# A conditioned attention and adapter chain over 32 batches on one core: the last five steps of the schedule written in an order of their own

**Profile.** How to read it: one execution, slowest core, us unless ns; L and a number is a source line. 1 busy time by engine, 2 the same in 40 slices (tenths; PEclk the granted TensorE clock), 3 DMA queues, 4 the chain that set the end, 5 groups by cost and what they waited for, 6 DMA issues and landing times.

```text
span 367.9 us, 14851 instructions
## 1 busy us (share of the span) xinstructions
PE 350.4 (95%) x5714; PEld 267.3 (73%) x5714; DVE 280.5 (76%) x422; ACT 282.8 (77%) x597; POOL 257.0 (70%) x291
## 2 busy tenths in 40 slices
PE   4999888999999999999999999999999999999874
PEld 3466657777787787778777777787778877777652
DVE  1579978888888888887878888888888788888521
ACT  1725766898888888888889888888888889867652
POOL 6654679877777787788778777778788877723211
PEclk9999999999999999999999999999999999999898
DMA  7974554465565656554555565565655555332311
GB/s 210 344 297 142 175 168 121 136 194 194 161 193 182 194 178 193 184 186 147 173 170 191 167 181 183 190 197 180 192 179 154 182 163 178 117 117 75 103 59 57
DMA packets 45497, 62.60 MB, mean 170 GB/s; under 512 B 6877, under 2 KB 23771, under 8 KB 45435
## 3 DMA queue, kind: packets, MB, share of 16 engines
q1 hardware_dynamic: 39530, 49.05, 43.7%
q10 hardware_dynamic: 5904, 12.67, 9.2%
HBM read 36.41 MB, written 16.89 MB: 145 GB/s over the span
## 4 chain that ended last, share of the span: by engine, by line
PE 82%; DVE 5%; issue 4%; DMA 3%; POOL 3%; ACT 2%; SPq 0%; ACTq 0%; DVEq 0%; POOLq 0%
PE ps_k L456 16%; PE ps_k L412 15%; PE ps L400 13%; PE ps_g L437 8%; PE ps_f L384 8%; PE ps_g L424 8%; PE ps_h L363 7%; PE ps_g L446 4%; DMA w3s<-w3T 2%; DMA bc<-rows_dram 1%; PE ps_g L389 1%; PE ps_h L368 1%; DVE vt L962 1%; DVE su L993 1%; POOL pb_all L746 1%
## 5 line engine op out<-in xcount | busy, mean ns | idle before, releaser
L766 POOL TENSOR_TENSOR wk<-w3s,bc 128x512 f32<-128x512 f32 x28 | 35.6, 1273 | 50.1 <-ACT pa L575 50.1
L456 PE MATMUL ps_k<-su,wo 128*128 128x256 f32 x256 | 64.3, 393 | 1.1 <-ACT wo L612 1.1
L412 PE MATMUL ps_k<-wk,x 128*128 128x256 f32 x256 | 63.7, 392 | 1.0 <-ACT su L651 1.0
L400 PE MATMUL ps<-x,w 128*128 128x256 f32 x256 | 60.7, 380 | 0.0
L412 PEld LDWEIGHTS ps_k<-wk,x 128*128 128x128 f32 x256 | 46.0, 189 | 16.7 <-issue 11.7
L456 PEld LDWEIGHTS ps_k<-su,wo 128*128 128x128 f32 x256 | 46.2, 190 | 9.4 <-ACT wo L612 1.3
L400 PEld LDWEIGHTS ps<-x,w 128*128 128x128 f32 x256 | 46.3, 190 | 6.1 <-issue 0.8
L740 POOL TENSOR_TENSOR x<-x,yc 128x512 f32<-128x512 f32 x32 | 41.2, 1286 | 13.2 <-DVE yc L941 13.2
L424 PE MATMUL ps_g<-bk,km 128*32 128x64 f32 x2048 | 45.7, 223 | 0.0
L752 POOL TENSOR_TENSOR su<-su,sinv 128x512 f32<-128x512 f32 x32 | 33.5, 1047 | 15.5 <-DVE sinv L982 15.5
L633 ACT ACTIVATE am<-pt,pair 128x512 f32<-128x512 f32 x64 | 42.7, 717 | 1.9 <-DVE pt L987 1.9
(11 more groups left out here) (110 smaller groups left out, 719.7 us busy)
## 6 DMA issues: line engine op xcount, KB each, us to landing
bc<-rows_dram SPq DMA_DIRECT2D x30, 448.0 KB, 3.9
xin<-xT SPq DMA_DIRECT2D x32, 256.0 KB, 2.7
bk<-ct SPq DMA_DIRECT2D x128, 64.0 KB
v_dram<-vt SPq DMA_DIRECT2D x32, 256.0 KB, 2.2
bv<-v_dram SPq DMA_DIRECT2D x128, 64.0 KB, 2.1
outT<-su ACTq DMA_DIRECT2D x32, 256.0 KB, 3.4
su<-wdec ACTq DMA_DIRECT2D x7, 480.0 KB, 5.4
w3s<-w3T SPq DMA_DIRECT2D x1, 768.0 KB, 6.7
```

Of the source, the lines that this page charges most:

```text
L400: mm = pe.matmul(ps_1[:, o * S:(o + 1) * S], w1[:, c, o * P:(o + 1) * P], x1[:, c * S:(c + 1) * S], start=(c == 0), stop=(c == C - 1), ski ...
L412: mm = pe.matmul(ps_k[:, a * D:(a + 1) * D], x2[:, slot, c * S + a * P:c * S + (a + 1) * P], wk[:, par, c, :], start=(c == 0), stop=(c == ...
L456: mm = pe.matmul(ps_o[:, o * S:(o + 1) * S], wo[:, par, c, o * P:(o + 1) * P], ot[:, c * S:(c + 1) * S], start=(c == 0), stop=(c == C - 1) ...
L766: pool.tensor_tensor(wk[:, par, :, :], wks[:, :, :], bc[:, par, R_DK:R_DK + D].unsqueeze(1).to_broadcast([P, C, D]), ALU.mult).then_inc(wk ...
```

**Timings so far.**

| what | value |
|---|---|
| time, median of 3 runs | 368.44 us (367.9 to 372.44) |
| the profiled execution | 369.69 us, its span 367.9 us |
| TensorE busy | 350.4 us, 95% of the span |
| VectorE, ScalarE, GpSimd busy | 76%, 77%, 70% |
| granted TensorE clock, mean | 0.992 |
| the chain that ended last, share of TensorE | 82% |
| store of a batch by ScalarE's queue (256 KB), issue to landing | 3.4 us median over all, 2.1 us median from 330 us on |

**Reference program.**

```python
x = x + L0(x)   # down to 64, relu, up to 256, plus x; scales from cond
x = x + L1(x)   # (x * style) @ W.T * demod + bias, clipped to +-256
# L2: q = k = v = kx, 16 heads of 16; the softmax runs over the heads j of one position
kx = modulated_linear(x, s, k_aff_w, k_aff_b, k_w, k_b).reshape(B, N, H, D)
A = softmax(einsum('bnhd,bnjd->bnhj', kx, kx) / sqrt(D), axis=-1)
out = einsum('bnhj,bnjd->bnhd', A, kx).reshape(B, N, F)
x = x + modulated_linear(out, s, o_aff_w, o_aff_b, o_w, o_b)
# L3: a weight of rank 30, decoded from the condition
U = (mu @ W_dec + b_dec).reshape(B, 257, 30)
x = x + einsum('bsd,bde->bse', x, U[:, :-1] @ V) + U[:, -1] @ V
```

**Patch.** The common step function now covers steps up to 28 only (B - 4). Steps 29 to 33 are replaced on every engine by a list of calls. On TensorE, scores of batch 31 come ahead of the layer 3 output of batch 27, and the attention of batch 31 ahead of layer 3 in of batch 29; on ScalarE `mask_keys(31)` and `mask_probs(31)` move up accordingly. In the last two batches z and x3 are not made by ScalarE and GpSimd: VectorE adds the bias to x2 ahead (`add_bias`) and then makes x3 in one operation for each half, straight from the projection in PSUM. The two projections write into other PSUM tiles (ps_1 and ps_f, ps_o and ps_s), so their halves do not share one, and batch 31 is turned into `sc` instead of `ot`. The last batch's output is added and stored half by half. SyncE issues the stores of batches 27 to 31, which ScalarE did before.

```diff
@@ -162,6 +162,9 @@
         pt_ready, am_ready = sem("pt_ready"), sem("am_ready")
         av_done, on_ready, t_done, ot_ready = sem("av_done"), sem("on_ready"), sem("t_done"), sem("ot_ready")
         o_done, z_ready, x3_ready = sem("o_done"), sem("z_ready"), sem("x3_ready")
+        o_half, x2o_ready, x3_half = sem("o_half"), sem("x2o_ready"), sem("x3_half")
+        l3_half, xo_half = sem("l3_half"), sem("xo_half")
         r_done, rr_ready, l3_done, xo_ready = sem("r_done"), sem("rr_ready"), sem("l3_done"), sem("xo_ready")
 
         def after(eng, s, b, per=1):
@@ -209,7 +212,7 @@
             with eng.Fori(FIRST, LAST - UNROLL + 1, UNROLL) as i:
                 for j in range(UNROLL):
                     step(i + j, (FIRST + j) % UNROLL)
-            for i in range(LAST, B + 2):
+            for i in range(LAST, B - 3):
                 step(i, i % UNROLL)
 
         block = ctx.enter_context(nc.Block())
@@ -281,6 +284,15 @@
                 values_out(b, b % 2)
             values_to_diagonal(B - 1, (B - 1) % 2)
 
+            for b in range(B - 5, B - 1):
+                after(sp, xo_ready, b)
+                sp.dma_start(outT[b].rearrange("p c s -> p (c s)"), xo[b % 2]).then_inc(out_st[b % 2], 16)
+            for c in range(C):
+                sp.wait_ge(*((xo_half, 1) if c == 0 else (xo_ready, B)))
+                sp.dma_start(outT[B - 1][:, c, :], xo[(B - 1) % 2][:, c * S:(c + 1) * S]).then_inc(out_st[(B - 1) % 2], 16)
+            sp.wait_ge(out_st[0], 16 * B // 2)
+            sp.wait_ge(out_st[1], 16 * B // 2 + 16)
         @block.tensor
         def _(pe):
 
@@ -353,11 +365,17 @@
                     after(pe, wd_ready, b)
                     pe.wait_ge(x_in[par], pair_count(b, par))
                     after(pe, hid_ready, b - 1)
+                last = isinstance(b3, int) and b3 >= B - 2
                 if has(b3):
                     after(pe, pb_ready, b3)
-                    after(pe, x3_ready, b3)
+                    if last:
+                        pe.wait_ge(x3_half, b3 - (B - 3))
+                    else:
+                        after(pe, x3_ready, b3)
                     after(pe, rr_ready, b3 - 1)
                 for c in range(C):
+                    if last and c == 1:
+                        after(pe, x3_ready, b3)
                     if has(b):
                         for n in range(HID // 32):
                             mm = pe.matmul(ps_h[32 * n:32 * n + 32, 0:S], wd[:, c, 32 * n:32 * n + 32], xin[:, par, c * S:(c + 1) * S],
@@ -386,10 +404,15 @@
                         if c == C - 1:
                             mm.then_inc(up_done, 1)
                     if has(b3):
-                        mm = pe.matmul(ps_l[:, c * S:(c + 1) * S], vms[LOWP, c * P:(c + 1) * P], rr[LOWP, :],
+                        last = isinstance(b3, int) and b3 == B - 1
+                        if last and c == 1:
+                            after(pe, ot_ready, b3)
+                        mm = pe.matmul((ps_t if last and c == 1 else ps_l)[:, c * S:(c + 1) * S], vms[LOWP, c * P:(c + 1) * P], rr[LOWP, :],
                                        start=True, stop=True, skip_group_check=True)
                         if c == C - 1:
                             mm.then_inc(l3_done, 1)
+                        elif isinstance(b3, int) and b3 == B - 1:
+                            mm.then_inc(l3_half, 1)
 
             def l1(b):
                 after(pe, w1_ready, b)
@@ -447,15 +470,30 @@
                 mm.then_inc(t_done, 1)
 
             def out_proj(b, par):
+                last = isinstance(b, int) and b >= B - 2
                 after(pe, wo_ready, b)
                 after(pe, ot_ready, b)
-                after(pe, z_ready, b - 1)
-                after(pe, kx_ready, last_row(b + 3))
+                if last and b == B - 2:
+                    after(pe, y1_ready, B - 1)
+                    after(pe, x1_ready, B - 1)
+                    outs, turned = (ps_1, ps_f), ot
+                elif last:
+                    after(pe, z_ready, B - 3)
+                    after(pe, kx_ready, B - 1)
+                    after(pe, sd_ready, B - 1)
+                    outs, turned = (ps_o, ps_s), sc
+                else:
+                    after(pe, z_ready, b - 1)
+                    after(pe, kx_ready, last_row(b + 3))
+                    outs, turned = (ps_o, ps_o), ot
                 for o in range(C):
                     for c in range(C):
-                        mm = pe.matmul(ps_o[:, o * S:(o + 1) * S], wo[:, par, c, o * P:(o + 1) * P],
-                                       ot[:, c * S:(c + 1) * S], start=(c == 0), stop=(c == C - 1),
+                        mm = pe.matmul(outs[o][:, o * S:(o + 1) * S], wo[:, par, c, o * P:(o + 1) * P],
+                                       turned[:, c * S:(c + 1) * S], start=(c == 0), stop=(c == C - 1),
                                        skip_group_check=True)
+                    if last and o == 0:
+                        mm.then_inc(o_half, 1)
                 mm.then_inc(o_done, 1)
 
 
@@ -509,8 +547,37 @@
 
             for i in range(-4, 0):
                 fill(i, i % UNROLL)
-            for i in range(0, B + 2):
+            for i in range(0, B - 3):
                 step(i, i % UNROLL)
+            def l3_in(b):
+                down_and_l3_in(B, 0, b, b % 2)
+            def l3_out(b):
+                up_and_l3_out(B, b)
+            l3_in(B - 5)
+            scores(B - 2, (B - 2) % 2)
+            out_proj(B - 4, (B - 4) % 2)
+            attend(B - 3, (B - 3) % 2)
+            scores(B - 1, (B - 1) % 2)
+            l3_out(B - 5)
+            turn(B - 3)
+            l3_in(B - 4)
+            out_proj(B - 3, (B - 3) % 2)
+            attend(B - 2, (B - 2) % 2)
+            l3_out(B - 4)
+            turn(B - 2)
+            attend(B - 1, (B - 1) % 2)
+            l3_in(B - 3)
+            turn(B - 1)
+            out_proj(B - 2, (B - 2) % 2)
+            l3_out(B - 3)
+            l3_in(B - 2)
+            out_proj(B - 1, (B - 1) % 2)
+            l3_out(B - 2)
+            l3_in(B - 1)
+            l3_out(B - 1)
 
         @block.scalar
         def _(act):
@@ -641,8 +708,11 @@
 
             def take_turned(b):
                 after(act, t_done, b)
-                after(act, o_done, b - 1)
-                act.copy(ot, ps_t).then_inc(ot_ready, 1)
+                if isinstance(b, int) and b == B - 1:
+                    after(act, ex_ready, b)
+                else:
+                    after(act, o_done, b - 1)
+                act.copy(sc if isinstance(b, int) and b == B - 1 else ot, ps_t).then_inc(ot_ready, 1)
 
             def z(b, par):
                 after(act, o_done, b)
@@ -722,8 +792,26 @@
 
             steps(act, step)
 
-            for par in range(2):
-                act.wait_ge(out_st[par], 16 * B // 2)
+            r(B - 5, (B - 5) % 2)
+            mask_keys(B - 1)
+            exp(B - 2)
+            z(B - 4, (B - 4) % 2)
+            make_wo(B - 3, (B - 3) % 2)
+            exp(B - 1)
+            take_turned(B - 3)
+            mask_probs(B - 2)
+            r(B - 4, (B - 4) % 2)
+            z(B - 3, (B - 3) % 2)
+            make_wo(B - 2, (B - 2) % 2)
+            mask_probs(B - 1)
+            take_turned(B - 2)
+            r(B - 3, (B - 3) % 2)
+            make_wo(B - 1, (B - 1) % 2)
+            take_turned(B - 1)
+            r(B - 2, (B - 2) % 2)
+            r(B - 1, (B - 1) % 2)
 
         @block.gpsimd
         def _(pool):
@@ -827,6 +915,11 @@
             scale_up(0, 0)
             pool.memset(bv[:, :, :, :], 0.0).then_inc(zero_v, 1)
             steps(pool, step)
+            probs(B - 2)
+            make_x3(B - 4, (B - 4) % UNROLL, (B - 4) % 2)
+            probs(B - 1)
+            make_x3(B - 3, (B - 3) % UNROLL, (B - 3) % 2)
 
         @block.vector
         def _(dve):
@@ -1061,6 +1154,60 @@
 
             steps(dve, step)
 
+            softmax_max(B - 2)
+            softmax_shift(B - 2)
+            softmax_sum(B - 2)
+            softmax_inverse(B - 2)
+            turn_attended(B - 3)
+            softmax_max(B - 1)
+            softmax_shift(B - 1)
+            make_out(B - 5, (B - 5) % 2)
+            turn_probs(B - 2)
+            softmax_sum(B - 1)
+            softmax_inverse(B - 1)
+            turn_probs(B - 1)
+            turn_attended(B - 2)
+            make_out(B - 4, (B - 4) % 2)
+            halves = [slice(c * S, (c + 1) * S) for c in range(C)]
+            def add_bias(b, x2o):
+                after(dve, x2_ready, B - 1)
+                after(dve, vt_ready, B - 1)
+                for c in range(C):
+                    ins = dve.tensor_scalar(x2o[:, halves[c]], x2[:, b % UNROLL, halves[c]], obs[:, c:c + 1], None, ALU.add)
+                ins.then_inc(x2o_ready, 1)
+            def last_x3(b, x2o, outs):
+                par = b % 2
+                after(dve, pb_ready, b)
+                after(dve, xo_ready, b - 2)
```

(23 more changed lines are left out.)

**After the run.** Faster: a run takes 0.73% less time than it did.

The changed kernel takes 366.57 us (median of 20 runs, 364.29 to 369.86) against 368.81 us for the kernel before, timed beside it (median of 20, 367.89 to 372.84). The ratio is 0.9927 with a 95% interval of 0.9902 to 0.9952: 0.7% faster. The ratio stands for 2.7 us and the two medians differ by 2.2 us, where 4.1 us were forecast.

A forecast was written before the change was run, and what follows sets the result against it. From about 333 us to the end, TensorE's fixed work and the gaps between its pieces were taken as the bound. Gains of 2 + 0.7 + 0.8 + 0.6 = 4.1 us gave 364.3 us, range 362.3 to 366.8 us.

The forecast's parts named there:

- Gaps: TensorE from 340 us to its last matmul: idle time of 4.2 us falls to some 2.5 us, so about 2 us go.
- a wait for batch 29: Remaining TensorE wait: ScalarE copies the turned batch 29 only after the exponential of batch 31; part of some 2.5 us.
- The wait for the masked probabilities of batch 31: Remaining TensorE wait in the new order, part of some 2.5 us in all; no size of its own.
- The lower clock: TensorE's granted clock of 0.83 between 340 and 350 us costs an estimated 1.5 us; half remains, giving 0.7 us.
- Earlier x3 and fewer places where TensorE drains: Last steps: the halves of the last x3 and fewer places where TensorE drains give 0.8 us.
- Behind the last matmul: End of kernel: VectorE's 0.69 us becomes about 0.35 us and the store is a half, 0.6 us together.
- The way to no gain: Last steps: ScalarE and VectorE wait for each other, gaps stay near 4.2 us, lower clock lasts longer; about 370 us.

**Why the prediction was right in its direction and too large in its size.**

The forecast was 364.3 us, 4.1 us less than the 368.44 us then known, with a range of 362.3 to 366.8 us. Measured were 366.57 us against 368.81 us and a ratio of 0.9927 (0.9902 to 0.9952): 2.2 us less by the medians, 2.7 us by the ratio. The sign, the place and the class (within 2%) were right, and the time lies 0.2 us inside the slow end of the range. The sum was too large, above all by what it expected from the halves and from fewer drains.

**The main cause.** TensorE idles less in the last steps: 2.65 us in place of 4.6 us from the last keys to the last matmul, both at full clock. Two changes work together. The scores and the attention of batch 31 come sooner, so its turned batch is ready 2.3 us before its projection, which in the kernel before waited 1.05 us. And VectorE makes x3 straight from the projection in two operations of 0.48 us, where ScalarE needed 1.02 us for z and GpSimd 1.09 us for the sum. That fits under the 1.06 us of layer 3 out, and so layer 3 in of batch 30 can stand ahead of the projection of batch 31. With the new order alone and x3 made the old way, TensorE waited 1.26 us and 1.27 us for x3 and the kernel was slower than before (371.66 us, ratio 1.0065, 1.003 to 1.0101). With the halves and stores alone in the old order it took 368.85 us (0.9973, 0.9937 to 1.0009). Together they give 0.9927: the new order as a whole pays only with x3 on VectorE. With x3 on VectorE but everything waited for whole it took 366.93 us (0.9939, 0.9902 to 0.9976), so VectorE carries that part and not the halves. From the start of the last keys' matmuls to the end of the span, at full clock, it was 35.36 us before, 34.30 us with the halves and stores alone and 32.63 us with both.

**Gaps, forecast to fall by 2 us: right in size, with one wait overlooked.** TensorE's idle time fell from 4.6 us to 2.65 us. The forecast's own working, 4.2 us before and 2.5 us after, gives 1.7 us, which it rounded to 2. One of the gaps was another than I had named. I expected a wait for batch 29, turned and copied late: that was 0.09 us. Instead the scores of batch 31 waited 1.0 us for their keys, for which the forecast had no term. SyncE issues the four transfers one behind the other, the fourth 1.8 us behind the first, and only then its landing time of 2.6 us counts. So the scores started 1.9 us sooner and the attention 1.3 us sooner, counted from the last keys, where 3 us each were forecast. The wait for the masked probabilities of batch 31, which I had named, was 0.58 us. As an example of a gap before I had named 1.06 us in which the last projection waited for its weights. Its weights were ready 0.56 us before it started; it waited for the turned batch, which was ready 0.10 us before.

**The lower clock, forecast 0.7 us: a wrong reading of one trace.** I read the clock of 0.83 between 340 and 350 us and the scores of 1.91 us as a cost that every execution of the kernel before pays, and took half of it as gained. The same kernel, run again, did those scores in 1.06 us at a clock of 1.00 there. The slow clock was worth 1.6 us in the first trace (36.96 against 35.36 us on the same stretch), and in the pair of executions at full clock the term is nothing. Over many executions it may be more than nothing. Of 59 executions of the kernel before in the experiments, 22 had a mean granted clock of 0.991 to 0.994, as the profiled one with that slow clock had (0.992). Their median is 370.08 us, 1.6 us above the 368.51 us of the 25 at 0.996 or more. Of 29 executions of the changed kernel, 2 were at 0.990 and 22 at 0.995 or more, with a median of 366.36 us. So at a high clock the change is worth about 2.2 us, and the rest of the 2.7 us of the ratio can be fewer executions with such a drop. That it is the same drop is not shown, as these executions have no trace.

The mean clock of the first 50 us was 0.93 in one of two traces of each kernel, and in the changed one that put the last keys at 334.14 us instead of 331.17 us. With the order alone the clock fell to 0.50 behind two gaps of more than 1.2 us, and the last four matmuls took 2.07 us instead of 1.13. That is one trace, and in two others the clock stayed at 1.00 behind a single gap of 1.7 us, so what a gap costs in clock is not shown. The Trainium skill ("TensorE: Matmul & The Clock Gate", section "What's actually happening") states that a gate passes the clock at 1.2 or 2.4 GHz by how busy TensorE has been of late. These traces agree as to the levels: 0.50 and 1.00 are the ones that last over 2 us. The Trainium skill states in the same section that the number of matmuls that run slow at the start of a kernel differs from run to run. These traces agree, and here the last steps differ too: the same scores ran at either level.

**Earlier x3 and fewer places where TensorE drains, forecast 0.8 us: mis-sized.** From the start of the last keys' matmuls to the end of the last matmul it took 32.1 us before and 29.8 us after at full clock, 2.3 us less. Of that 2.0 us are the gaps, which leaves 0.3 us. What the halves and the fewer drains bring is shorter gaps, and those were in the term above already.

**Behind the last matmul, forecast 0.6 us: nearly right.** The rest of the span was 3.3 us before and 2.8 us after, 0.5 us less. With everything whole, but x3 still on VectorE, the kernel needed 0.8 us more from the scores of batch 31 on, 0.6 us of it from the start of the last four matmuls.

The sum as measured in the two executions at full clock is 2.0 + 0 + 0.3 + 0.5 = 2.8 us, against 2.7 us of the stretch.

**The way to no gain that I had named** was that ScalarE and VectorE wait for each other, with gaps that stay and a clock that falls for longer. The whole kernel does not do this. With the order alone something close to it came true, through ScalarE and GpSimd: gaps of 1.26 us, a clock of 0.50 and a time 0.65% above that of before.

What stays open: the scores moved sooner, with the last projections in the old order and x3 made the old way, gave 0.9986 (0.9937 to 1.0035), which does not separate a gain from none. Only its trace speaks for about 1 us, with 35.07 us on the stretch and 0.7 us of a longer wait for keys in it. SyncE's issue of the stores was in every variant and was not tried by itself. Each kind of kernel has one or two traces, so differences of some tenths of a microsecond between them rest on single executions.

**What to carry to other kernels.**

Compare two traces from a common mark in the program, at the same granted clock, and run the kernel before several times before booking a slow clock in its trace as a cost of every execution: here one trace showed it and the next did not. An order that puts a consumer right behind its producer pays only when what lies between them is shorter than the work that covers it: here 0.9 us fits under 1.06 us and 2.1 us does not, and the order alone made the kernel slower. When a consumer of several DMAs (transfers by the DMA engines) moves forward, add the time until one queue has issued the last of them, here 1.8 us for four, and not only the landing of one.

**What the runs showed of the hardware that was not expected.**

Four transfers of 64 KB issued in a row by SyncE kept it for 2.88 to 3.50 us in the eight traces, and in the six traces that show landings the median landing of these four was 2.5 to 2.8 us, less than that. One issue took 0.46 to 1.71 us (median 0.59), and the fourth was the longest, with 1.10 us or more. The Trainium skill ("DMA: Bandwidth & Descriptors", section "Issuing engines are not separate DMA queues") says that issuing from several engines at once saves only the time on the sequencer, which it calls usually small beside the DMA itself. Here one issue was shorter than one landing (1.9 us or more), but not small beside it, and four in a row were longer. The longest landing among the last four transfers varied from 2.6 to 3.3 us between executions, and with it the start of the scores, which came 8.2 to 8.3 us behind the last keys in three traces and 9.0 us behind them in two.
